# Causal masks of one megakernel: PE's mask products against GpSimd selections on the probabilities

## The chip, the cores and the metric

The kernel runs on one core of one Trainium2 chip. The metric is device time in microseconds of one execution, the median of the runs shown. The engines are PE (TensorE), DVE (VectorE), ACT (ScalarE), POOL (GpSimd) and SP (SyncE, which here issues most of the DMAs).

## The reference, cut to what matters

Eight sequences of 512 tokens with 128 channels pass through four attention layers with small networks between them. Each attention has 16 heads of 8 channels. Two of the four are causal: in the "bits" layer a query sees no later key, and the scores carry a bias that is itself a product of two small vectors per token; in the "alibi" layer a slope times the distance is added.

```python
# bits (_L0_attn_b)
scores = sips_alpha[0] * jnp.tanh(raw / sips_beta[0])
scores = scores + lam * hamming[:, None, :, :] + lat
scores = jnp.where(causal[None, None], scores, -jnp.inf)
attn = jax.nn.softmax(scores, axis=-1)
# alibi (_L1_attn_b)
att = att + _alibi_causal_mask(T, H, x.dtype)[None]
att = jax.nn.softmax(att, axis=-1)
```

The other two ("rope", "flat") attend to all 512 keys and have no mask.

## The kernel before, in words

The work is one software pipeline over 128 groups. A group is one sequence, one attention and 4 of its 16 heads; four groups in a row are a run (one sequence, one attention). Runs come in the order rope 0 to 3, bits 0 to 3, flat 0 to 3, rope 4 to 7, bits 4 to 7, flat 4 to 7, alibi 0 to 7. So there are 32 bits groups, in two stretches, and 32 alibi groups at the end.

Scores are held transposed: a tile has 128 keys on the partitions and queries along the free axis. `units(G)` cuts a group into tiles of up to 512 columns. A causal group has 11: key tile 0 with 4 units (one head, 512 queries each), key tile 1 with 4 units (one head, 384 queries), key tile 2 with 2 units (two heads of 256), key tile 3 with one unit (four heads of 128). In each head's part the first 128 queries meet the 128 keys of the tile on the diagonal, and only there is half of the square masked.

Every engine runs its own list of instructions in order, and all lists are written out by walking the same clock of ticks, 16 to a group. The constants `LAG`, `BIAS_AT`, `BIAS_LAG`, `EXP_LAG` and `PV_LAG` say how many ticks behind a unit its later steps stand in their engine's list. For a unit at tick t:

- PE, `scores` (L710 through `tile_product`): the product of keys and queries into one of three PSUM banks `ps_st`. For alibi, each head's product is followed by a second product that adds the mask: identity times `mask_kq` on the 128 diagonal columns (L1216). PE waits here until ACT has read the bank of three units before.
- ACT, `from_scores` (L1390): for alibi the exponential straight from `ps_st` into a slot of the ring `probs` (18 slots of 128x512 f32, in SBUF); for bits the tanh.
- bits only: at t+1 PE, `bias_tile` (L1182), the product of the bit vectors into a bank of `ps_max`, followed in each head by the mask product (L1184); at t+2 DVE, `exponent` (L2047), alpha times the tanh plus that bank; at t+4 ACT, `exp_in_place` (L1405).
- PE, `times_v` (L1234): probabilities times values, into `ps_o`, for one key tile (bits) or two (alibi) at once. For bits it stands 3 ticks behind the last exp of key tiles 0 to 2 (unit tick + `PV_LAG` - 3 = t+7 against t+4) and 4 behind that of key tile 3. For alibi it stands 7 and 8 ticks behind the exp. It waits on `exp_done`.

For alibi (and rope and flat) the row maxima are found ahead of this: `max_tile` on PE (L710, L707, with a mask product of its own at L1156) and `reduce_max` on DVE (L2024).

Beside this run the side chains: the layer norms, projections, output projections, small networks and routed experts of other sequences. Each has a window of ticks and a pace, and its steps are given to the engines' lists at the ticks that the planner `chain_of` works out. POOL had only such side steps before: `root` and the last quarter of a layer norm (L1447, L1449, L1456), `split_k` and `split_q` (L1462, L1464, L1466, L1468: an f32 tile cut into three bf16 parts, 4 instructions each), the mixing of the small network (L1520 to L1535), the experts (L1556 to L1596). In POOL's list a whole step is written at one tick, so its instructions stand together.

Of the kernel before, what the change touches and what calls it, by code (L numbers as in the profile page):

```python
# [8 lines left out]
BF16 = mybir.dt.bfloat16  # L9
U32 = mybir.dt.uint32  # L10
I32 = mybir.dt.int32
ALU = mybir.AluOpType
# [129 lines left out]
def setup(nc, d, w, al):  # L142
# [4 lines left out]
    def load(name, shape, src, dt=F32, needed=rest):  # L147
        t = sb(name, shape, dt)
        needed.append((t[:], src))
        w[name] = t  # L150
        return t
# [8 lines left out]

    load("ident_bf", [P, P], d.ident_bf, BF16)
    load("mask_qk", [P, P], d.mask_qk, BF16)
    load("mask_kq", [P, P], d.mask_kq, BF16)
    load("b1_wT", [P, 3 * D], d.b1_wT)
    load("a2_wqT", [P, D], d.a2_wqT)
    load("a2_wkT", [P, D], d.a2_wkT)
# [136 lines left out]
def layers(nc, d, w, x_in, mids, shareds, outs, tag):  # L303
# [23 lines left out]
    def units(G):  # L327

        if causal(kind_of(G)):
            return ([(kt, [j]) for kt in range(2) for j in range(GH)] + [(2, [0, 1]), (2, [2, 3])]  # L330
                    + [(3, [0, 1, 2, 3])])
        return [(kt, [j]) for kt in range(TT) for j in range(GH)]
# [11 lines left out]
    for t in range(16 * NG + EXP_LAG):  # L344
        unit = unit_at.get(t - EXP_LAG)
        if unit and not has_max(unit[0]):
            exp_no[unit] = len(exp_no) + 1
        unit = unit_at.get(t)
        if unit and has_max(unit[0]):
            exp_no[unit] = len(exp_no) + 1  # L350
        elif unit:
            tanh_no[unit] = len(tanh_no) + 1
    last_of = {(G, kt): max(i for i, unit in enumerate(units(G)) if unit[0] == kt)
               for G in range(NG) for kt in range(TT)}
    exps_until, most = {}, 0
# [23 lines left out]
    def visit(G):  # L379

        return 1 if kind_of(G) == "bits" else PV_KT
# [124 lines left out]
    with ExitStack() as ctx:  # L506
# [151 lines left out]
        st_ps = sem("st_ps")  # L658
        tanh_done = sem("tanh_done")
        exp_done = sem("exp_done")  # L660
        pv_done = sem("pv_done")
        o_read = sem("o_read")
        o_rden = sem("o_rden")
# [71 lines left out]
        with nc.Block() as block:  # L735
# [185 lines left out]
            def _(pe):  # L921
# [248 lines left out]
                def bias_tile(G, i):  # L1170

                    kt, heads = units(G)[i]
                    n_q, q0 = queries(G, kt), P * kt
                    if i == 0:
                        pe.wait_ge(hq_in[G % HQ_RING], 16 * NPART * (bits_no[G] // HQ_RING + 1))
                        n = no.bits[runs[groups[G][0]][1]]
                        if groups[G][1] == 0:
                            pe.wait_ge(hk_in[n % 2], 16 * (n // 2 + 1))
                    n = no.bits[runs[groups[G][0]][1]]
                    out = ring_bank(("bias", G, i))[:, 0:n_q * len(heads)]  # L1180
                    for m, j in enumerate(heads):
                        nc.tensor.matmul(out[:, n_q * m:n_q * m + n_q], hk_stack[:, n % 2, q0:q0 + P],  # L1182
                                         hq_ring[:, G % HQ_RING, T * j + q0:T * j + T], start=True, stop=False)
                        last = nc.tensor.matmul(out[:, n_q * m:n_q * m + P], w.ident_bf[:], w.mask_kq[:],  # L1184
                                                start=False, stop=True)
                    last.then_inc(ring_full, 1)

                def scores(G, i):
# [19 lines left out]
                            pe.wait_ge(tanh_done, tanh_no[before])  # L1208
                    rows = ALL_ROWS if has_max(G) else SCORE_ROWS
                    out = ps_st[:, e % SB, 0:n_q * len(heads)]  # L1210
                    masked = kind == "alibi"
                    for m, j in enumerate(heads):
                        last = tile_product(out[:, n_q * m:n_q * m + n_q], k_ring, G, j, kt, rows,
                                            along(q_ring, G, j, rows, T - n_q, T), not masked)
                        if masked:
                            last = nc.tensor.matmul(out[:, n_q * m:n_q * m + P], w.ident_bf[:], w.mask_kq[:],  # L1216
                                                    start=False, stop=True)
                    last.then_inc(st_ps, 1)

                def times_v(G, kt):  # L1220
                    r, g = groups[G]
                    kind, s, a = runs[r]
                    pe.wait_ge(exp_done, exps_until[G, kt + visit(G) - 1])
                    if kt == 0:
                        if g == 0:
                            pe.wait_ge(c.v_ev, no.qk[s, a] + 1)
# [202 lines left out]
            def _(pool):  # L1429
                g_ = nc.gpsimd  # L1430

                def late(s, i):
# [7 lines left out]
                    pool.wait_ge(c.b_split, 3)  # L1440
                    g_.tensor_tensor(b_parts[:, 2], b_rest, b_parts[:, 1], ALU.subtract).then_inc(c.b_split, 1)

                def root(s, key):

                    n = no.norm[key]
                    pool.wait_ge(c.ln_mv, n + 1)
                    g_.tensor_tensor(ve[:], mv[:, :, 1], w.eps[:, 0:TT], ALU.add).then_inc(c.var_eps, 1)  # L1447
                    pool.wait_ge(c.var_eps, n + 1)
                    g_.tensor_tensor(rstd[:], ve[:], w.neg_half[:, 0:TT], ALU.pow).then_inc(c.rstd, 1)  # L1449
# [121 lines left out]
                def expert(R, ch):  # L1571
# [21 lines left out]
                    for s in range(SLOTS):  # L1593
# [8 lines left out]
                                             "post_flat": post_flat, "ffn": ffn, "moe": moe, "gate": gate,  # L1602
                                             "expert": expert}))
                for tick in range(FIRST_TICK, ticks):
                    side.upto(tick)
                side.upto(ALL_TICKS)
            @block.vector
# [529 lines left out]
def constants():  # L2137
# [4 lines left out]
    c["ident_bf"] = np.eye(P).astype(bf)  # L2142
    above = np.triu(np.ones((P, P)), 1)
    c["mask_qk"] = (NEG * above).astype(bf)
    c["mask_kq"] = (NEG * above.T).astype(bf)
    freq = (1.0 / np.float32(10000.0) ** (np.arange(0, HD, 2, dtype=np.float32) / np.float32(HD))).astype(np.float32)
    ang = (np.arange(T, dtype=np.float32)[:, None] * freq[None, :]).astype(np.float32)
    cos = np.repeat(np.concatenate([np.cos(ang), np.cos(ang)], 1).T, H, 0).astype(np.float32)
# [83 lines left out]
```

## Time and profile before

| | |
|---|---|
| median of 3 runs | 2097.39 us (2094.68 to 2101.88) |
| the profiled execution | 2109.92 us |
| its span, first to last instruction | 2108.1 us |
| busy over the span | PE 1804.4, DVE 1623.5, ACT 1227.0, POOL 587.3 us |
| the stretches with masks moved by the change | bits, about 318 to 515 us and 1115 to 1320 us; alibi, about 1592 to 2050 us |

Durations are read from the profiled execution, which took 2109.92 us; 1.8 us of it lie outside the span of the instructions. PE's records overlap, since matmuls are pipelined: a product of 128 columns is recorded with some 0.22 us although the next one starts much earlier, so its record isn't its price. A POOL, DVE or ACT record is about what the engine was held for.

### The profile page before, as it was taken

The page shows a single profiled execution, that of the slowest core. Times are in us where ns is not written, and L with a number is a line of the kernel's source. Part 1 is how long each engine was busy: PE and PEld are TensorE (multiplying, and loading weights), DVE is VectorE, ACT ScalarE, POOL GpSimd, SP SyncE. Part 2 cuts the span into 40 slices and gives each one's busy share as a digit, 9 for nine tenths or more (in the row PEclk, how much of TensorE's full clock was granted, in tenths as well). Part 3 has the DMA queues.
Part 4 walks back from the last instruction along what each step waited for, and adds up shares of the span by engine and source line. Part 5 has one row for each costly group of instructions (what it writes and reads, how often), then busy time and mean ns, then how long its engine had stood idle before and what let it go on. Part 6 is the DMA issues. An engine that isn't in the chain of part 4 may idle for free.

```text
span 2108.1 us, 43562 instructions
## 1 busy us (share of the span) xinstructions
PE 1804.4 (86%) x15933; PEld 796.5 (38%) x15933; DVE 1623.5 (77%) x3795; ACT 1227.0 (58%) x2413; POOL 587.3 (28%) x709
## 2 busy tenths in 40 slices
PE   3998988998998889887888898998888889988884
PEld 1332324443333332232333443333334545555542
DVE  7998857888888888787766878887876767777763
ACT  0566668996665455454557997665554535554450
POOL 2332333332221122233333342222212322223203
PEclk7999999998999899999999999999999989998995
DMA  4212133342122112111133432122121312221101
GB/s 132 65 59 63 51 93 105 105 127 59 51 56 65 55 56 70 57 47 51 51 86 105 113 100 70 52 67 65 56 73 57 89 40 90 88 89 60 58 24 19
DMA packets 127800, 148.73 MB, mean 71 GB/s; under 512 B 43213, under 2 KB 104321, under 8 KB 127585
## 3 DMA queue, kind: packets, MB, share of 16 engines
q1 hardware_dynamic: 124798, 143.79, 23.2%
q0 software_dynamic: 768, 1.31, 0.4%
q8 instruction: 127, 2.08, 0.4%
q10 hardware_dynamic: 2020, 0.83, 0.2%
q14 instruction: 87, 0.70, 0.1%
HBM read 101.65 MB, written 43.71 MB: 69 GB/s over the span
## 4 chain that ended last, share of the span: by engine, by line
PE 46%; DVE 29%; ACT 10%; issue 8%; POOL 4%; DMA 2%; ACTq 0%; SPq 0%; POOLq 0%; DVEq 0%
DVE n_neg_max L2024 13%; PE n_ps_o L1234 12%; PE n_ps_st L710 5%; PE n_ps_max L710 5%; ACT w_probs L1390 4%; PE n_ps_max L966 4%; PE n_ps_max L707 3%; ACT w_probs L1405 2%; PE n_ps_st L707 2%; DVE n_o_t L2059 2%; DVE n_stats L1622 2%; PE n_ps_max L1020 1%; DVE w_probs L2047 1%; PE n_ps_max L956 1%; ACT n_xnT L1277 1%
## 5 line engine op out<-in xcount | busy, mean ns | idle before, releaser
L1390 ACT ACTIVATE w_probs<-n_ps_st 128x512 f32<-128x512 f32 (+1 forms) x1728 | 958.2, 589 | 738.0 <-PE n_ps_st L710 288.4
L2024 DVE TENSOR_REDUCE n_neg_max<-n_ps_max 128x1 f32<-128x512 f32 x1376 | 880.8, 664 | 272.5 <-PE n_ps_max L1156 98.9
L710 PE MATMUL n_ps_st<-w_q_ring,w_k_ring 98*128 98x512 bf16 (+7 forms) x1536 | 471.8, 338 | 8.7 <-ACT w_probs L1390 7.6
L1234 PE MATMUL n_ps_o<-w_probs,w_vx 128*9 128x512 f32 (+3 forms) x4096 | 449.1, 547 | 6.6 <-DVE n_o_t L2059 3.5
L710 PE MATMUL n_ps_max<-w_k_ring,w_q_ring 96*128 96x512 bf16 (+3 forms) x1024 | 345.2, 355 | 46.1 <-DVE n_neg_max L2024 22.2
L2047 DVE SCALAR_TENSOR_TENSOR w_probs<-w_probs,w_alpha,n_ps_max 128x512 f32<-128x512 f32 (+1 forms) x352 | 237.3, 685 | 79.1 <-ACT w_probs L1390 52.6
L1447 POOL TENSOR_TENSOR n_ve<-n_mv,w_eps 128x4 f32<-128x4 f32 x80 | 15.9, 199 | 826.0 <-DVE n_mv L1627 678.1
L707 PE MATMUL n_ps_max<-w_k_ring,w_q_ring 96*32 96x512 bf16 x2048 | 217.3, 402 | 27.8 <-DVE n_neg_max L2024 12.2
L1405 ACT ACTIVATE w_probs<-w_probs 128x512 f32<-128x512 f32 (+1 forms) x352 | 219.1, 622 | 5.3 <-DVE w_probs L2047 4.4
L707 PE MATMUL n_ps_st<-w_q_ring,w_k_ring 98*32 98x512 bf16 x2048 | 213.2, 398 | 0.0
L710 PEld LDWEIGHTS n_ps_st<-w_q_ring,w_k_ring 98*128 98x128 bf16 (+1 forms) x1536 | 147.2, 101 | 147.6 <-ACT w_probs L1390 51.0
L710 PEld LDWEIGHTS n_ps_max<-w_k_ring,w_q_ring 96*128 96x128 bf16 x1024 | 101.6, 100 | 241.2 <-DVE n_neg_max L2024 91.4
L1234 PEld LDWEIGHTS n_ps_o<-w_probs,w_vx 128*9 128x9 f32 x4096 | 88.9, 93 | 222.5 <-issue 166.0
L1182 PE MATMUL n_ps_max<-n_hq_ring,n_hk_stack 117*128 117x256 bf16 (+3 forms) x512 | 141.7, 309 | 3.1 <-ACT n_xnT L1277 0.9
L707 PEld LDWEIGHTS n_ps_max<-w_k_ring,w_q_ring 96*32 96x32 bf16 x2048 | 60.1, 98 | 142.1 <-DVE n_neg_max L2024 59.4
L2059 DVE STREAM_TRANSPOSE n_o_t<-n_ps_o 128x512 f32<-128x512 f32 x128 | 90.3, 705 | 26.6 <-PE n_ps_o L1234 26.4
L1216 PE MATMUL n_ps_st<-w_mask_kq,w_ident_bf 128*128 128x128 bf16 x512 | 103.1, 226 | 0.0
L1462 POOL CAST n_k_parts<-n_k 128x512 bf16<-128x512 f32 (+1 forms) x40 | 24.4, 609 | 280.7 <-ACT n_k L1317 122.4
L1184 PE MATMUL n_ps_max<-w_mask_kq,w_ident_bf 128*128 128x128 bf16 x512 | 101.9, 224 | 0.0
L1156 PE MATMUL n_ps_max<-w_mask_qk,w_ident_bf 128*128 128x128 bf16 x512 | 101.2, 223 | 0.0
L956 PE MATMUL n_ps_max<-w_ident,n_xn 128*128 128x128 f32 x256 | 43.7, 295 | 50.5 <-DVE n_xn L1633 50.2
L1449 POOL TENSOR_TENSOR n_rstd<-n_ve,w_neg_half 128x4 f32<-128x4 f32 x80 | 82.0, 1025 | 6.3
(289 smaller groups left out, 2145.7 us busy)
## 6 DMA issues: line engine op xcount, KB each, us to landing
w_q_ring<-q_scratch SPq DMA_DIRECT2D x384, 96.0 KB
w_k_ring<-k_scratch SPq DMA_DIRECT2D x96, 288.0 KB
n_hq_ring<-u_scratch SPq DMA_DIRECT2D x96, 156.0 KB
k_scratch<-n_k_parts SPq DMA_DIRECT2D x32, 384.0 KB, 3.6
q_scratch<-n_q_parts SPq DMA_DIRECT2D x32, 384.0 KB, 3.2
w_k_ring<-k_scratch SPq DMA_DIRECT2D x96, 96.0 KB
u_scratch<-n_k_parts SPq DMA_DIRECT2D x8, 288.0 KB
u_scratch<-n_k_parts SPq DMA_DIRECT2D x24, 96.0 KB
```

Of the source, the lines that this page charges most:

```text
L707: last = nc.tensor.matmul(out[32 * u:32 * u + 32], stack[:, 4 * t + u, 32 * j:32 * j + 32], moving, start=True, stop=stop)
L710: return nc.tensor.matmul(out, stack[:, j, P * t:P * t + P], moving, start=True, stop=stop)
L1156: last = nc.tensor.matmul(out[:, keys - P:keys], w.ident_bf[:], w.mask_qk[:], start=False, stop=True)
L1182: nc.tensor.matmul(out[:, n_q * m:n_q * m + n_q], hk_stack[:, n % 2, q0:q0 + P], hq_ring[:, G % HQ_RING, T * j + q0:T * j + T], start=True ...
L1184: last = nc.tensor.matmul(out[:, n_q * m:n_q * m + P], w.ident_bf[:], w.mask_kq[:], start=False, stop=True)
L1216: last = nc.tensor.matmul(out[:, n_q * m:n_q * m + P], w.ident_bf[:], w.mask_kq[:], start=False, stop=True)
L1234: last = nc.tensor.matmul(ps_o[32 * j:32 * j + HD + 1, T - n_q:T], vx[:, r % V_RING, k, GH * g + j, :], probs[unit_no[G, i] % P_RING][:, a ...
L1390: return nc.scalar.activation(probs[e % P_RING][:, 0:n], ps_st[:, e % SB, 0:n], function)
L1405: nc.scalar.activation(probs[e % P_RING][:, 0:n], probs[e % P_RING][:, 0:n], ACT.Exp).then_inc(exp_done, 1)
L2024: v.tensor_reduce(neg_max[:, n % 2, qt, heads[0]:heads[-1] + 1], ps_max[:, r % RB, 0:keys * len(heads)].rearrange("p (j k) -> p j k", k=keys),
L2047: v.scalar_tensor_tensor(out=probs[e % P_RING][:, 0:n], in0=probs[e % P_RING][:, 0:n], scalar=w.alpha[:, 0:1], in1=ps_max[:, r % RB, 0:n], ...
L2059: v.transpose(o_t[:].rearrange("p b e -> p (b e)"), ps_o[:]).then_inc(o_read, 1)
```

## The change

The mask products at L1184 (bits) and L1216 (alibi) and the constant `mask_kq` go. The probabilities of the diagonal squares are then wrong above the diagonal, and a new step on POOL, `select`, sets them to zero in place, for each unit of a causal group one instruction over all of its heads (128, 256 or 512 columns). It waits for the unit's exp and stands one tick behind it in POOL's list, ahead of the side steps of that tick. `times_v` of a causal group waits for the last selection of its key tiles in place of the exp.

```diff
-    load("mask_kq", [P, P], d.mask_kq, BF16)
...
+    select_no = {}
+    select_at = {}
+    for unit in all_units:
+        if causal(kind_of(unit[0])):
+            select_no[unit] = len(select_no) + 1
+            select_at[unit_tick(*unit) + LAG + 1 + (0 if has_max(unit[0]) else EXP_LAG)] = unit
...
                     for m, j in enumerate(heads):
-                        nc.tensor.matmul(out[:, n_q * m:n_q * m + n_q], hk_stack[:, n % 2, q0:q0 + P],
-                                         hq_ring[:, G % HQ_RING, T * j + q0:T * j + T], start=True, stop=False)
-                        last = nc.tensor.matmul(out[:, n_q * m:n_q * m + P], w.ident_bf[:], w.mask_kq[:],
-                                                start=False, stop=True)
+                        last = nc.tensor.matmul(out[:, n_q * m:n_q * m + n_q], hk_stack[:, n % 2, q0:q0 + P],
+                                                hq_ring[:, G % HQ_RING, T * j + q0:T * j + T], start=True, stop=True)
...
-                                            along(q_ring, G, j, rows, T - n_q, T), not masked)
-                        if masked:
-                            last = nc.tensor.matmul(out[:, n_q * m:n_q * m + P], w.ident_bf[:], w.mask_kq[:],
-                                                    start=False, stop=True)
+                                            along(q_ring, G, j, rows, T - n_q, T))
...
-                    pe.wait_ge(exp_done, exps_until[G, kt + visit(G) - 1])
+                    if causal(kind):
+                        pe.wait_ge(selected, select_no[G, last_of[G, kt + visit(G) - 1]])
+                    else:
+                        pe.wait_ge(exp_done, exps_until[G, kt + visit(G) - 1])
...
+                def select(G, i):
+
+                    kt, heads = units(G)[i]
+                    n = queries(G, kt)
+                    pool.wait_ge(exp_done, exp_no[G, i])
+                    diagonal = w.probs[:, unit_no[G, i] % P_RING, 0:n * len(heads)].rearrange(
+                        "p (h n) -> p h n", h=len(heads))[:, :, 0:P]
+                    g_.affine_select(out=diagonal, in_=diagonal, pattern=[[0, len(heads)], [1, P]],
+                                     compare_op=ALU.is_ge, fill=0.0, base=0, channel_multiplier=-1
+                                     ).then_inc(selected, 1)
...
                 for tick in range(FIRST_TICK, ticks):
+                    if tick in select_at:
+                        select(*select_at[tick])
                     side.upto(tick)
```

The mask product of the row maxima (L1156) stays.

## Rows read from the trace of the kernel before

**Rows 1.** The page's head and busy times: us (share of the span) xinstructions.

```profile
span 2108.1 us, 43562 instructions
PE 1804.4 (86%) x15933; PEld 796.5 (38%) x15933; DVE 1623.5 (77%) x3795; ACT 1227.0 (58%) x2413; POOL 587.3 (28%) x709
```

**Rows 2.** Stretches: us, busy of PE PEld DVE ACT POOL, PEclk, DMA share, GB/s.

```profile
318.00:515.00 197.00, 174.62 (x1657) 86.50 (x1655) 159.53 (x335) 169.33 (x355) 67.59 (x76) 0.96 0.37 104
1115.00:1320.00 205.00, 181.36 (x1751) 87.62 (x1749) 170.25 (x357) 176.61 (x370) 67.59 (x76) 0.98 0.36 98
1592.00:2050.00 458.00, 404.08 (x3606) 233.54 (x3604) 333.74 (x899) 223.57 (x431) 110.03 (x138) 0.94 0.23 68
```

**Rows 3.** Chain that ended last, shares by line: the first bits stretch, then alibi.

```profile
by line: ACT w_probs L1390 16.7%; issue 14.8%; ACT w_probs L1405 12.0%; DVE w_probs L2047 6.4%; PE n_ps_st L710 5.3%; PE n_ps_o L1234 4.5%; PE n_ps_max L1182 4.4%; PE n_ps_max L1020 3.1%; PE n_ps_max L966 3.0%; PE n_ps_max L1054 2.3%; PE n_
...
by line: PE n_ps_o L1234 11.8%; issue 9.5%; DVE n_neg_max L2024 8.7%; PE n_ps_st L710 8.5%; PE n_ps_max L710 8.1%; PE n_ps_st L1216 3.4%; PE n_ps_max L1156 3.1%; PE n_ps_max L966 2.6%; DMA n_x<-out_a 2.4%; PE n_ps_max L1079 1.9%; PE n_ps_ma
```

**Rows 4.** The chain from 1850 to 1866 us: shares, then one piece (start, us).

```profile
by line: PE n_ps_o L1234 20.9%; PE n_ps_max L710 20.3%; PE n_ps_st L710 20.0%; PE n_ps_st L1216 8.7%; PE n_ps_max L966 8.4%; PE n_ps_max L1156 7.3%; PE n_ps_max L1020 6.8%; PE n_ps_max L979 5.9%; PE n_ps_max L1165 2.0%; PE n_ps_max L1008 2.
...
1854.39 0.06 PE n_ps_st L1216
```

**Rows 5.** Groups by form, alibi's mask product: busy us, mean ns | idle before.

```profile
L1216 PE MATMUL n_ps_st<-w_mask_kq,w_ident_bf 128*128 128x128 bf16 x512 | 103.1, 226 | 0.0
```

**Rows 6.** Groups by form, POOL over the whole span.

```profile
L1456 POOL TENSOR_SCALAR n_xn<-n_x,n_mv,n_rstd 128x128 f32<-128x128 f32 x48 | 38.6, 804 | 5.0
L1528 POOL TENSOR_TENSOR n_mid<-n_mid,n_xnT 128x512 f32<-128x512 f32 x16 | 20.4, 1278 | 1.3
L1462 POOL CAST n_k_parts<-n_k 128x512 bf16<-128x512 f32 x32 | 19.5, 609 | 263.1 <-ACT n_k L1317 122.4 <-DVE n_k L1761 84.0 <-ACT n_k L1312 56.7
L1447 POOL TENSOR_TENSOR n_ve<-n_mv,w_eps 128x4 f32<-128x4 f32 x80 | 15.9, 199 | 826.0 <-DVE n_mv L1627 678.1 <-DVE n_mv L1866 147.9
```

**Rows 7.** Groups of POOL in the first bits stretch, 318 to 515 us.

```profile
L1520 POOL TENSOR_TENSOR n_act_a<-n_xnT 128x512 f32<-128x512 f32 x4 | 4.1, 1036 | 14.6 <-ACT n_xnT L1277 14.6
...
L1462 POOL CAST n_q_parts<-n_q 128x512 bf16<-128x512 f32 x3 | 1.8, 613 | 0.0
...
L1447 POOL TENSOR_TENSOR n_ve<-n_mv,w_eps 128x4 f32<-128x4 f32 x8 | 1.6, 202 | 76.0 <-DVE n_mv L1627 76.0
```

**Rows 8.** Timeline of POOL around one pair of splits (start us, us).

```profile
417.05 0.61 POOL L1462 CAST n_k_parts<-n_k 128x512 bf16<-128x512 f32 x1 [5.90 <-ACT n_k L1317]
...
420.77 0.62 POOL L1462 CAST n_q_parts<-n_q 128x512 bf16<-128x512 f32 x1
...
423.39 1.16 POOL L1468 TENSOR_TENSOR n_q_parts<-n_q_rest,n_q_parts 128x512 bf16<-128x512 f32 x1
```

**Rows 9.** Timeline of ACT in the same stretch, bits.

```profile
420.58 0.52 ACT L1405 ACTIVATE w_probs<-w_probs 128x384 f32<-128x384 f32 x1
...
422.47 0.64 ACT L1405 ACTIVATE w_probs<-w_probs 128x512 f32<-128x512 f32 x1
...
425.98 0.52 ACT L1390 ACTIVATE w_probs<-n_ps_st 128x384 f32<-128x384 f32 x1
```

**Rows 10.** Timeline of PE there: values' products of key tiles 1, 2; then scores.

```profile
421.66 0.83 PE L1234 MATMUL n_ps_o<-w_probs,w_vx 128*9 128x384 f32 x8
...
423.52 0.62 PE L1234 MATMUL n_ps_o<-w_probs,w_vx 128*9 128x256 f32 x8
...
424.36 0.33 PE L710 MATMUL n_ps_st<-w_q_ring,w_k_ring 96*128 96x384 bf16 x1
```

**Rows 11.** Timeline in alibi: a group's last exp on ACT, then its product on PE.

```profile
1852.49 0.60 ACT L1390 ACTIVATE w_probs<-n_ps_st 128x512 f32<-128x512 f32 x1 [1.06 <-PE n_ps_st L1216]
...
1858.30 0.84 PE L1234 MATMUL n_ps_o<-w_probs,w_vx 128*9 128x256 f32 x16
```

**Rows 12.** Groups by form: one line of DVE with two SBUF inputs, for q and for k.

```profile
L1761 DVE TENSOR_TENSOR n_q<-n_act_a,n_act_b 128x512 f32<-128x512 f32 x8 | 7.4, 928 | 0.3
L1761 DVE TENSOR_TENSOR n_k<-n_act_a,n_act_b 128x512 f32<-128x512 f32 x8 | 5.5, 692 | 0.3
```

More of the change, by code:

```diff
@@ L660, in layers @@
         exp_done = sem("exp_done")
+        selected = sem("selected")
         pv_done = sem("pv_done")
@@ L1210, in scores @@
                     out = ps_st[:, e % SB, 0:n_q * len(heads)]
-                    masked = kind == "alibi"
                     for m, j in enumerate(heads):
                         last = tile_product(out[:, n_q * m:n_q * m + n_q], k_ring, G, j, kt, rows,
-                                            along(q_ring, G, j, rows, T - n_q, T), not masked)
-                        if masked:
-                            last = nc.tensor.matmul(out[:, n_q * m:n_q * m + P], w.ident_bf[:], w.mask_kq[:],
-                                                    start=False, stop=True)
+                                            along(q_ring, G, j, rows, T - n_q, T))
                     last.then_inc(st_ps, 1)
@@ L2144, in constants @@
     c["mask_qk"] = (NEG * above).astype(bf)
-    c["mask_kq"] = (NEG * above.T).astype(bf)
     freq = (1.0 / np.float32(10000.0) ** (np.arange(0, HD, 2, dtype=np.float32) / np.float32(HD))).astype(np.float32)
```

## The prediction, made blind

> **What bounds the kernel now.** I read the head of the page first, then the busy times of the three stretches in which the change acts, then the chain of waits there, and last single timelines. The head [rows 1] shows PE at 86% and POOL at 28%: work goes from the fullest engine to the emptiest. That is an average over stages, so the stretches decide [rows 2]. In bits ACT is busy 169.33 of 197 us (86%) and 176.61 of 205: each unit passes through ACT twice, as tanh and as exp. PE shows 89%, but its records overlap. In alibi PE shows 404 of 458 us (88%), DVE 73%, ACT 49%. The chain agrees [rows 3]: in the first bits stretch ACT's two lines lead with 16.7% and 12.0%; in alibi PE's lines lead, and the mask product L1216 itself holds 3.4%. Where alibi runs unhindered PE is the whole chain and L1216 has 8.7% of it, in pieces of 0.06 us [rows 4]. That, not the recorded mean of 226 ns [rows 5], is the price of one mask product on PE. So alibi is PE's stage, bits is ACT's stage, and what PE saves counts in alibi first.
>
> **Part 1, what goes from PE in alibi.** There are 512 products (16 in each of 32 groups) at 0.06 us, 31 us of PE's time. On the path lie 3.4% of 458 us, that is 15.6 us [rows 3]; the rest stands beside other waits, DVE's row maxima above all (8.7% of the same chain). Those come next where PE gets shorter, so I take 14. Ends: 8 and 25, a little short of all 31.
>
> **Part 2, what goes from PE in bits.** Again 512 products and 31 us of PE. L1184 isn't among the printed shares of the chain, so it has less than the smallest whole one, 2.3% of 197 us: under 4.5 us a stretch, under 9 in both [rows 3]. With ACT leading I take 4. Ends: 0 and 9.
>
> **Part 3, what one selection costs.** No row of this trace shows one. POOL's nearest rows [rows 6]: 4 columns with two inputs take 199 ns (L1447) and a cast of 512 columns, one input, takes 609 (L1462), so the line through them gives 0.30 us for 128 columns, 0.40 for 256, 0.61 for 512. The line to the slowest two-input row (L1528, 1278 for 512) gives 0.46, 0.73 and 1.28. The tensor-scalar row takes 804 for 128 columns (L1456). A selection reads one tensor, like the cast, but has to count an index and compare it for each element. I take the middle of the two lines, 0.38, 0.57 and 0.95; the ends are the cast's line and L1456. A causal group has 8, 2 and 1 of them: 5.1 us, and 328 us over 64 groups. In a bits stretch of 16 groups that is 82 us on top of 67.59 [rows 2], so POOL goes from 34% to about 75%; in alibi from 24% to 60%.
>
> The Trainium skill (GPSIMD Engine Reference, Engine selection) holds one-input work on this engine to run at roughly line rate. The cast agrees with that and L1456, also one tensor in, doesn't; by the rule the sum of part 4 would move towards the first rival.
>
> **Part 4, what waits for POOL in bits.** This is the term that decides. A product with the values (L1234) is 3 ticks behind the last exp of key tiles 0 to 2. A bits group takes 197 / 16 = 12.3 us, so a tick is 0.77 us and the distance 2.3 us, most of which PE already uses up by running ahead of ACT: the product at 421.66 starts 0.56 us after the exp that ends at 421.10 [rows 9, 10]. Into this gap goes a selection, on an engine that runs its list in order and holds whole steps of the side chains. The largest is a pair of splits, one block of 7.5 us, from 417.05 to 424.55 [rows 8]. Now with selections in tick order: the k split holds POOL until 420.77; three selections of key tile 1 follow, to 421.9, so the product of 421.66 is 0.3 us late; the q split follows for 3.78 us, to 425.7; two selections of two heads each follow, to 426.8, and with 0.1 for the hand-over the product of 423.52 starts at 426.9, 3.4 us late. Behind it on PE stand the scores of 424.36 (0.84 us later, record 0.33) [rows 10], ready at 428.1, for which ACT started its tanh at 425.98 [rows 9]. ACT is so 2.1 us late, and ACT is the path. A stretch has three such pairs (the q cast counts 3 [rows 7]): 6 x 2.1 = 12.6 us, and about 2.4 more for the split of the bit vectors that follows one pair in each stretch: 15. The mixing of the small network (4 in a stretch [rows 7], steps of up to 2.3 us) holds a product for less than half as long; I take 0.5 us each, 4 in all. That mixing has PE waiting for it already, and each now has a selection or two in front of it: 8 x 0.5 = 4 us. Ends for this part, 23 us in all: 6 (PE's lead absorbs most) and 45.
>
> **Part 5, what waits for POOL in alibi.** The group's last exp ends at 1853.09 and its product starts at 1858.30 [rows 11]. A selection and one split (3.8 us) fit into these 5.2 us, so the product itself costs nothing; without that cover a pair would cost what it costs in bits. But POOL's own steps are links of side chains, and each can find one selection ahead of it: 2 us, ends 0 and 8.
>
> **Part 6, the rest at nothing.** One load of 32 KB on SP's queue goes, ahead of the first group, where a few dozen others stay. A slot of `probs` is used again 18 units later, more than a group, so a product 3 us late frees it in time. DVE has one line here with two inputs from SBUF that takes 928 ns for q and 692 for k [rows 12], and it is q's that runs while POOL splits k. Selections will meet such instructions of DVE, one a group in the output step: 64 x 0.24 us at most, 15 us of DVE's time, beside PE or ACT; I take 0 and keep 5 for the range. The Trainium skill (GPSIMD Engine Reference, Key points) says that the two engines share their way to SBUF, with contention where DVE has two SBUF inputs. That speaks against the change, and the two rows agree.
>
> **The sum.** -14 - 4 + 15 + 4 + 4 + 2 = +7 us on the profiled execution, 2109.92 us, whose span is 2108.1. That execution is 12.5 us (0.6%) over the median of the runs shown, 2097.39; the difference set on the median gives 2104 us.
>
> **Rivals.**
> *PE's lead absorbs the wait (faster).* If a selection costs what the cast's line says and a pair costs ACT 0.5 us, the sum is -18 + 3 + 2 + 1 = -12, 2085 us. It decides where a product is held for less than what PE's lead covers, 3.4 - 2.1 = 1.3 us by the example. For it: PE is up to three score banks ahead of ACT, and POOL is idle for two thirds of these stretches [rows 2]. Against it: the pair above outlasts these banks.
> *POOL fills up in bits (slower).* At the two-input line a group costs 3.7 + 1.5 + 1.3 = 6.4 us and POOL is busy 85% there. A pair costs 2.7 us, and the norm steps (8 in a stretch [rows 7], 0.5 us each) and mixings (1.5 each) now hold products too: 16 for the pairs, 2 for the bit vectors, 8, 12 and 6 in front of the mixings make 44; with -14 - 4 + 2 that is +28, 2125 us.
> *POOL is the bound (slower still).* At L1456's price each instruction takes 0.80, or 12.9 us a group if it goes with the columns. With 4.2 us of side work POOL has 13 to 17 us in a group of 12.3, and the kernel takes 2140 us or far more. For it: L1456 shows that one tensor in doesn't make POOL fast.
> *It does nothing.* The masks lie in PE's gaps and the selections in POOL's: 2097 us.
>
> **How the numbers follow.** Chances: my sum 0.40 (2097 to 2113), the lead absorbs it 0.30 (2078 to 2091), POOL fills up 0.18 (2113 to 2140), POOL is the bound 0.07, nothing 0.05. The predicted time is that of the likeliest, 2104; its own range is 2097 to 2113. The range 2080 to 2140 leaves out the far part of the first rival and the third, less than 2 in 10. A measurement of this kernel tells about 0.3% (6.3 us) from no change. Faster by more is the first rival and a little: 0.32. Within: half of the forecast and the case of nothing: 0.24. Slower: the rest, 0.44.
>
> **What would show it.** POOL's page would have a new line with 704 instructions; its mean says which line of part 3 holds. In alibi L1216 is gone and the stretch is some 12 us shorter; if it isn't, part 1 fails. In bits PE waits for POOL's selection ahead of L1234, in total some tens of us, at the pairs of splits above all, and the two stretches are together some 20 us longer; if PE waits there and ACT's gaps don't grow, part 4 fails. A selection over 0.6 us for 128 columns, or POOL waiting on its own code, would make all of this wrong.

## The result and the profile after

| | before | after |
|---|---|---|
| median (lowest to highest) | 2099.64 us, 4 runs (2094.68 to 2118.99) | 2166.35 us, 4 runs (2152.91 to 2169.89) |
| the profiled execution | 2109.92 us | 2152.91 us |
| its span | 2108.1 us | 2151.2 us |

The ratio is 1.0294 with an interval of 1.0226 to 1.0363: the change makes the kernel about 62 us slower (the two medians differ by 67). After's profiled execution is the lowest of its four and before's lies 10 us over its median, so the two traces differ by only 43 us. Two further executions of before, beside the experiments, took 2497 and 4118 us and are left out of all ratios.

Head and busy times of after, from the page (the same lines as [rows 1]):

```profile
span 2151.2 us, 42218 instructions
...
PE 1770.9 (82%) x14909; PEld 741.5 (34%) x14909; DVE 1633.9 (76%) x3795; ACT 1224.2 (57%) x2413; POOL 820.7 (38%) x1413
```

PE lost the 1024 products, POOL gained 704 instructions and 233 us, and the span grew. No engine but POOL has become fuller (28 to 38%); the others wait more. POOL's groups by form show what a selection costs:

```profile
L1453 POOL TENSOR_SCALAR_AFFINE_SELECT w_probs<-w_probs 128x128 f32<-128x128 f32 x512 | 148.2, 299 | 301.8 <-ACT w_probs L1408 154.3 <-ACT w_probs L1393 145.8
L1463 POOL TENSOR_TENSOR n_rstd<-n_ve,w_neg_half 128x4 f32<-128x4 f32 x80 | 82.2, 1028 | 6.3
L1453 POOL TENSOR_SCALAR_AFFINE_SELECT w_probs<-w_probs 128x256 f32<-128x256 f32 x128 | 52.5, 416 | 55.2 <-ACT w_probs L1393 32.1 <-ACT w_probs L1408 22.2
L1453 POOL TENSOR_SCALAR_AFFINE_SELECT w_probs<-w_probs 128x512 f32<-128x512 f32 x64 | 41.1, 642 | 12.1 <-ACT w_probs L1408 5.6 <-ACT w_probs L1393 5.2
```

The price is 0.30, 0.42 and 0.64 us for 128, 256 and 512 columns, which is the cheap end of the prediction's part 3. So the loss isn't that a selection itself is slow.

The stretches of after in the view of [rows 2]: both bits stretches from their first tanh to the next stage's first exp, then the first seven of alibi's eight runs (columns: us, busy PE PEld DVE ACT POOL, PEclk, DMA share, GB/s):

```profile
317.00:559.00 242.00, 191.12 (x1685) 79.60 (x1687) 180.24 (x366) 184.68 (x382) 131.70 (x257) 0.89 0.32 88
1129.00:1366.00 237.00, 185.39 (x1678) 78.35 (x1677) 178.71 (x366) 182.79 (x381) 128.19 (x253) 0.93 0.31 85
1630.00:2050.00 420.00, 348.90 (x2753) 189.72 (x2752) 308.39 (x825) 192.02 (x381) 206.83 (x438) 0.90 0.24 72
```

With the same bounds the stretches of before last 220.7, 214.5 and 412.3 us at a PEclk of 0.95, 0.98 and 0.94. Bits is 21 and 23 us longer, as much as the whole difference of 43 us (alibi's seven runs are 8 us longer, the rest of the kernel some 10 us shorter). ACT does the same work in it and falls from 83 and 85% to 76 and 77%; POOL stands at 54%, far from full. The granted clock is lower in all three.

PE's waits in the two bits stretches, the longest in total (us in total, times, longest):

```profile
PE n_ps_o L1237 <- POOL w_probs L1453: 31.4, 25, 3.4
PE n_ps_max L1049 <- POOL n_mid L1542: 4.7, 2, 2.5
...
PE n_ps_o L1237 <- POOL w_probs L1453: 35.6, 26, 3.9
PE n_ps_max L1060 <- POOL n_act_b L1549: 3.3, 3, 1.2
```

Here is the new wait. Over all releasers PE waits 50.6 us in the first stretch, where it waited 24.0 before. One of the 25 holds, on the timelines of POOL, ACT and PE (start us, us, [idle before]):

```profile
416.71 0.20 POOL L1461 TENSOR_TENSOR n_ve<-n_mv,w_eps 128x4 f32<-128x4 f32 x1 [1.41 <-DVE n_mv L1643]
416.99 1.03 POOL L1463 TENSOR_TENSOR n_rstd<-n_ve,w_neg_half 128x4 f32<-128x4 f32 x1
418.12 0.85 POOL L1470 TENSOR_SCALAR n_xn<-w_x,n_mv,n_rstd 128x128 f32<-128x128 f32 x1
418.94 1.62 POOL L1453 TENSOR_SCALAR_AFFINE_SELECT w_probs<-w_probs 128x128 f32<-128x128 f32 x4
```

```profile
415.71 0.52 ACT L1408 ACTIVATE w_probs<-w_probs 128x384 f32<-128x384 f32 x1 [0.29 <-DVE w_probs L2063]
...
420.76 0.60 ACT L1393 ACTIVATE w_probs<-n_ps_st 128x512 f32<-128x512 f32 x1 [1.51 <-PE n_ps_st L716]
```

```profile
416.04 0.38 PE L716 MATMUL n_ps_st<-w_q_ring,w_k_ring 96*128 96x512 bf16 x1
419.30 0.83 PE L1237 MATMUL n_ps_o<-w_probs,w_vx 128*9 128x384 f32 x8 [2.88 <-POOL w_probs L1453]
420.06 0.39 PE L1188 MATMUL n_ps_max<-n_hq_ring,n_hk_stack 117*128 117x512 bf16 x1
420.29 0.38 PE L716 MATMUL n_ps_st<-w_q_ring,w_k_ring 96*128 96x512 bf16 x1
```

The exp on which the product depends ends at 416.23. POOL is then in a norm step: it has been waiting for DVE's `n_mv`, runs three instructions, and comes to the selection only at 418.94. The product at 419.30 is 2.88 us late, the next scores stand behind it and come at 420.29, and ACT, which has no further bank of scores to read, stands for 1.51 us. It is the prediction's mechanism link by link; but the step in front is a norm, not a pair of splits. In the first stretch 79 of 176 selections start more than 0.15 us after their exp has ended; call these held. Together they are held for 86.4 us of the stretch (overlaps counted once), and in 62 of these POOL is busy with side steps: 26 us of splits (L1476 to L1482), 21 of mixings (L1534 to L1549) and 15 of norms (L1461, L1463, L1470).

The chain of waits in that stretch, where ACT's two lines led before [rows 3], is now PE's:

```profile
by line: PE n_ps_o L1237 11.5%; issue 8.8%; PE n_ps_max L1188 7.8%; PE n_ps_st L716 7.4%; POOL w_probs L1453 5.7%; ACT w_probs L1393 4.3%; DVE w_probs L2063 4.0%; ACT w_probs L1408 3.8%; PE n_ps_max L713 3.3%; POOL n_rstd L1463 2.6%; POOL n
```

### The profile page after: what moved, and what is told of

Its sections match the earlier page's. It is cut to its first block, busy times and chain, and to the rows that moved or that the text cites. A ratio compares the mean times of both kernels' runs of the same rounds, so it can differ in the third digit from the quotient of the medians.

```text
span 2151.2 us, 42218 instructions
## 1 busy us (share of the span) xinstructions
PE 1770.9 (82%) x14909; PEld 741.5 (34%) x14909; DVE 1633.9 (76%) x3795; ACT 1224.2 (57%) x2413; POOL 820.7 (38%) x1413
## 4 chain that ended last, share of the span: by engine, by line
PE 44%; DVE 30%; POOL 10%; issue 6%; ACT 6%; DMA 3%; ACTq 0%; SPq 0%; POOLq 0%; DVEq 0%
DVE n_neg_max L2040 14%; PE n_ps_o L1237 12%; PE n_ps_st L716 5%; PE n_ps_max L716 5%; PE n_ps_max L972 4%; PE n_ps_max L713 3%; ACT w_probs L1393 2%; DVE n_stats L1638 2%; PE n_ps_st L713 2%; DVE n_o_t L2075 2%; POOL w_probs L1453 2%; PE n_ps_max L1188 2%; PE n_ps_max L962 1%; PE n_ps_max L1026 1%; POOL n_rstd L1463 1%
## 5 line engine op out<-in xcount | busy, mean ns | idle before, releaser
L1393 ACT ACTIVATE w_probs<-n_ps_st 128x512 f32<-128x512 f32 (+1 forms) x1728 | 944.9, 585 | 781.8 <-PE n_ps_st L716 549.8
L716 PE MATMUL n_ps_max<-w_k_ring,w_q_ring 96*128 96x512 bf16 (+3 forms) x1024 | 349.9, 359 | 50.1 <-DVE n_neg_max L2040 23.4
L1453 POOL TENSOR_SCALAR_AFFINE_SELECT w_probs<-w_probs 128x128 f32<-128x128 f32 (+2 forms) x704 | 238.8, 352 | 369.1 <-ACT w_probs L1393 183.1
L1408 ACT ACTIVATE w_probs<-w_probs 128x512 f32<-128x512 f32 (+1 forms) x352 | 211.6, 601 | 5.4 <-DVE w_probs L2063 4.8
L1461 POOL TENSOR_TENSOR n_ve<-n_mv,w_eps 128x4 f32<-128x4 f32 x80 | 16.0, 200 | 476.7 <-DVE n_mv L1643 391.6
L1476 POOL CAST n_k_parts<-n_k 128x512 bf16<-128x512 f32 (+1 forms) x40 | 24.4, 610 | 190.1 <-DVE n_k L1777 82.9
L1463 POOL TENSOR_TENSOR n_rstd<-n_ve,w_neg_half 128x4 f32<-128x4 f32 x80 | 82.2, 1028 | 6.3
L713 PEld LDWEIGHTS n_ps_st<-w_q_ring,w_k_ring 98*32 98x32 bf16 x2048 | 59.5, 98 | 62.8 <-issue 27.1
```

The costliest lines, as they stand in the source:

```text
L713: last = nc.tensor.matmul(out[32 * u:32 * u + 32], stack[:, 4 * t + u, 32 * j:32 * j + 32], moving, start=True, stop=stop)
L716: return nc.tensor.matmul(out, stack[:, j, P * t:P * t + P], moving, start=True, stop=stop)
L1393: return nc.scalar.activation(probs[e % P_RING][:, 0:n], ps_st[:, e % SB, 0:n], function)
L1408: nc.scalar.activation(probs[e % P_RING][:, 0:n], probs[e % P_RING][:, 0:n], ACT.Exp).then_inc(exp_done, 1)
L1453: g_.affine_select(out=diagonal, in_=diagonal, pattern=[[0, len(heads)], [1, P]], compare_op=ALU.is_ge, fill=0.0, base=0, channel_multipli ...
```

## The experiments

Three theories stood at the start. **W**: selections stand behind whole side steps of POOL, and PE, then ACT, wait for them in bits. **K**: PE without its mask products is granted a lower clock, and that is the loss. **L**: any instruction between exp and product costs PE the lead that it has over ACT, whatever stands in front of it.

The table gives for each kernel the median, the ratio to the kernel before on the same chip with its 95% interval, and from its one trace: the length of both bits stretches together, PE's waits in them (those on the selection in brackets, all lines of the view of waits added up), the length of alibi's first seven runs, PE's waits there, and the time in these seven runs that the trace's clock records show at the lower of the clock's two levels (1.2 GHz; the other is 2.4).

| kernel | median us | ratio | bits us | waits | alibi us | waits | at 1.2 GHz |
|---|---|---|---|---|---|---|---|
| before | 2099.64 | | 435.2 | 47.6 (0) | 412.3 | 49.2 | 51 |
| after | 2166.35 | 1.0294 [1.0226, 1.0363] | 479.9 | 101.5 (67.0) | 420.5 | 70.9 | 82 |
| e1_neither | 2100.11 | 0.9989 [0.9955, 1.0024] | 431.9 | 64.0 (0) | 420.7 | 63.9 | 96 |
| e2_both | 2174.30 | 1.0359 [1.0310, 1.0407] | 482.3 | 83.9 (55.9) | 431.8 | 60.2 | 79 |
| e6_alibi_only | 2115.35 | 1.0077 [1.0049, 1.0104] | 429.2 | 48.3 (0) | 428.0 | 74.1 | 96 |
| e7_bits_only | 2153.14 | 1.0243 [1.0186, 1.0301] | 482.6 | 100.9 (65.9) | 414.2 | 48.1 | 61 |
| e8_mask_twice | 2108.76 | 1.0030 [1.0005, 1.0055] | 434.2 | 34.0 (0) | 413.8 | 40.0 | 27 |
| e4_split_spread | 2152.03 | 1.0245 [1.0191, 1.0298] | 466.5 | 91.2 (54.3) | | | |
| e9_all_spread | 2145.64 | 1.0180 [1.0126, 1.0235] | 456.2 | 88.0 (45.4) | | | |
| e10_short_side_steps | 2098.82 | 0.9983 [0.9961, 1.0005] | 427.7 | 69.5 (38.3) | 423.1 | 71.4 | 92 |
| e11_before_short_side_steps | 2073.77 | 0.9855 [0.9815, 0.9896] | 417.3 | 39.8 (0) | 408.1 | 50.8 | 41 |
| e3_pv_later | 2193.87 | 1.0450 [1.0393, 1.0507] | 466.1 | 77.1 (3.0) | | | |
| e5_before_pv_later | 2172.64 | 1.0344 [1.0280, 1.0408] | 454.2 | 59.3 (0) | | | |
| e12_alibi_select_late | 2111.62 | 1.0048 [1.0022, 1.0074] | 428.7 | 49.8 (0) | 425.7 | 73.1 | 89 |

Lengths of one and the same stage differ between traces: bits lasts 428.7 to 435.2 us in the three kernels that leave it as it was, alibi's seven runs 420.5 and 428.0 in the two with the same code there. Differences under some 7 us are therefore read from the medians or left open.

**Each half of the change by itself.** e7 makes the change in bits alone, e6 in alibi alone.

```diff
-        if causal(kind_of(unit[0])):
+        if kind_of(unit[0]) == "bits":
...
+                    masked = kind == "alibi"
```

> Selections in bits alone; alibi keeps its mask products and has no selection. Theory W: both bits stretches are longer by 40 to 50 us together, alibi is as before, 2140 to 2160 us in all. If the loss of the change were spread over the whole kernel by a lower clock, this would take about half of it, 2115 to 2135 us.

> Selections in alibi alone; the bit biases keep their mask product on PE and bits has no selection. If bits holds the whole loss (theory W with the clock beside it), this takes 2093 to 2110 us, with bits as before (about 221 and 215 us) and alibi within 10 us of 516, its gain of 15 us of products eaten by the lower clock. If alibi's selections cost time as well, 2115 us or more.

Measured: +51 us for bits (2.43% of 2102), +16 for alibi (0.77%). Together that is the whole change: the halves add up, and three quarters lie in bits.

**The products and the selections apart.** e1 has neither, so it leaves the masking of the scores out; e2 has both; e8 has every product twice and no selection.

```diff
-                    if tick in select_at:
-                        select(*select_at[tick])
```

> The changed kernel without the selections and without the wait for them: neither engine masks alibi's scores and the bit biases (that part of the computation is left out; the masks of the row maxima stay), and times_v waits for the exp as before. Theory W (in bits PE is held at times_v by selections that stand in POOL's list behind whole side steps, and that is the whole loss): the two bits stretches are 0 to 9 us shorter than before, alibi 8 to 25 us shorter, 2075 to 2090 us in all. Rival K (the granted clock of TensorE falls because PE has fewer products to do, and that eats the gain and makes the loss): bits spends as long at the lower clock level as in the changed kernel (52 and 34 us against 24 and 8 before), alibi about 136 us against 105, no stage gets shorter, 2095 us or more.

```diff
+                        last = nc.tensor.matmul(out[:, n_q * m:n_q * m + P], w.ident_bf[:], w.mask_kq[:],
+                                                start=False, stop=True)
```

> Both at once: the mask products stay on PE and the selections run on POOL and are waited for, so each score is masked twice. Theory W: bits loses as much as in the changed kernel or some us more, 40 to 55 us over both stretches; alibi loses 0 to 15 us; 2140 to 2170 us in all, and bits shows the lower clock for as long as the changed kernel does, because PE is held there. Rival K: with PE's products back the clock in bits is that of before (24 and 8 us at the lower level), bits loses under 15 us, 2095 to 2115 us.

```diff
+                        nc.tensor.matmul(out[:, n_q * m:n_q * m + P], w.ident_bf[:], w.mask_kq[:],
+                                         start=False, stop=False)
```

> The kernel before with each of the 1024 mask products on PE given out twice (the mask is added twice, which changes no probability). No selections. Theory of a fixed price (each product on PE's path costs its 0.06 us, as the prediction's parts 1 and 2 had it): alibi 12 to 31 us longer, bits 0 to 9, 2112 to 2135 us, clock as before (0.943 in the middle of its runs). Rival, the clock pays it back (as the run without masks and selections had 0.929 and no gain): the mean granted clock is 0.95 or more, and the time within 8 us of before.

e2 keeps all products and loses the same in bits, 482.3 us against 479.9. So K falls as the cause of the loss there. But e1 is no faster than before: without 1024 products and with nothing in their place the kernel takes the same time, where parts 1 and 2 promised 18 us less (a ratio of 0.991, outside the interval). And e8, with 1024 products more, costs 6 us (0.30%), 0.006 us for each, a tenth of the 0.06 at which the chain shows one [rows 4]. Where the rest of their time goes can be seen from the two runs of alibi for which the clock is full in all three traces, runs 3 and 4 of 0 to 7 (view of stretches, columns as above; before, e1, e8, with 128, no and 256 mask products):

```profile
1774.90:1877.20 102.30, 93.78 (x902) 54.86 (x901) 81.08 (x219) 56.32 (x107) 24.53 (x32) 1.00 0.28 87
```

```profile
1767.30:1867.00 99.70, 87.11 (x774) 47.23 (x773) 81.67 (x219) 54.55 (x108) 24.56 (x32) 1.00 0.29 89
```

```profile
1761.80:1867.40 105.60, 99.50 (x1030) 63.22 (x1029) 81.57 (x219) 57.60 (x107) 24.51 (x32) 1.00 0.28 84
```

At a full clock 128 products fewer save 2.6 us and 128 more cost 3.3: 0.020 and 0.026 us each, or 10 to 13 us for the 512 of alibi, which is about what part 1 took. PEclk is 1.00 in these three rows; over the seven runs it isn't. The lower level holds for 27 us with the products twice, 51 with them once, 96 without them: the 10 us saved are given back in the other runs, where the clock is lower. Runs 0, 5 and 6 show it: they have 20, 25 and 29 us at the lower level in e1 for 14, 14 and 7 in before, and last 2.7, 2.7 and 6.3 us longer. PE's waits have the same order as the lower level, 40.0, 49.2 and 63.9 us. Over whole executions the median of the granted clock is 0.948 with the products twice, 0.940 to 0.942 with them once and 0.929 without them.

These traces are single executions, e8's the fastest of its ten and e1's one of its slower ones, but all executions together say the same. In those of the kernel before, 49 beside the experiments, the mean clock lies between 0.926 and 0.948, and 0.01 less of it goes with some 15 us more. Set against a straight line through those of the same chip, e1 lies 18 us under the kernel before and e8 19 us over it: at the same clock a product is worth some 0.018 us (an estimate), near the price at a full clock. Whether the lower clock makes PE's waits longer or the waits lower the clock, no run tells apart.

The Trainium skill (TensorE: Matmul & The Clock Gate, What's actually happening) says that a gate passes half or all of PE's clock, by how busy PE has been lately. The trace agrees: 27, 51 and 96 us at the lower level in the order of PE's load.

**What holds the selections in bits.** e4 cuts each split into its four instructions and gives them out at different ticks, so that selections can pass between them; e9 does the same to the norms and the mixings. e10 runs the splits and the mixings on 4 columns in place of all after the first time, which leaves the rest of that computation out, and e11 does that to the kernel before, as its control.

```diff
-                def split(src, rest_, out, sem_, first, done):
+                def split(src, rest_, out, sem_, first, done, at):
...
+                    yield at + 0.9
```

> The changed kernel with POOL's splits (4 instructions, 3.7 us in one step) given out over four ticks, so that selections can go in between; nothing else is changed. Theory W with the splits as the main block, as the prediction had it: bits regains 10 to 20 of its 45 us, what is left belongs to the mixing of the small network and the norms; 2125 to 2150 us. If the splits are not the main block, under 5 us come back. Rival K: no change from the changed kernel.

```diff
+                    yield at + 0.5
...
+                    yield 1.9
...
+                    yield 3.7
```

> The changed kernel with all of POOL's longer side steps given out over several ticks: the splits as in the run with spread splits, and the norms and the mixing of the small network one instruction at a time, so that a selection waits for one instruction at most. Theory W (the selections' place behind whole side steps): bits regains more than the 13 us of the spread splits, 25 us or more of the 45, 2125 to 2148 us in all. Rival L (any selection between exp and times_v costs PE its lead, however free POOL is): no more than the spread splits gave, 2148 to 2160 us.

```diff
+                    if first > 0:
+                        src, rest_, out = src[:, 0:4], rest_[:, 0:4], out[:, :, 0:4]
...
+                    few = T if n == 0 else 4
```

> The changed kernel with POOL's splits and mixings working on 4 of the 512 columns after the first time (the other columns keep older values, so this part of the computation is left out), all waits kept: POOL's blocks of 6 to 11 us in bits shrink to 2 us. To be compared with the same shortening in the kernel before. Theory W: bits is less than 12 us longer over both stretches than in that control, and the whole 5 to 25 us longer (alibi's share stays). Rival L: bits is 30 us or more longer than in the control, the whole 45 us or more.

> The control: the kernel before, masks on PE, with POOL's splits and mixings on 4 of the 512 columns after the first time (the rest of that computation is left out). PE waits for the mixing in places, so some us less than before: 2060 to 2100 us. No theory hangs on it by itself.

Bits shrinks from 479.9 us to 466.5 with the splits spread, 456.2 with all spread, and 427.7 with short steps, where the control has 417.3. So the change costs bits 45 us as it stands and 10 us when the steps in front of the selections are short: W carries some three quarters of the loss. Short steps also take work off POOL. Spreading keeps POOL's work, and gives back 24 of the 45 us; a selection there still finds single instructions in front of it. In e9's first stretch 76 selections are held, for 1.22 us each in the mean, where after has 79 at 1.91 us and e10 36 at 1.23 us. e4 and e9 have no control of their own, so what the spreading itself costs stays open. PE's waits on the selection in e10's first bits stretch:

```profile
PE n_ps_o L1237 <- POOL w_probs L1453: 19.5, 23, 2.9
```

Almost as many of PE's waits are left (23 for 25), but they are shorter. What holds the selections now is above all the norm step, which e10 doesn't shorten (15.2 of the 17.5 us in which POOL is busy with side steps while a selection is held), so even of the 10 us not all speaks for L. In the median e10 is 25 us over its control; 10 of these lie in bits, the rest in alibi.

**More room for the product.** e3 sets `PV_LAG` to 13 in the changed kernel, three ticks later, and e5 in the kernel before.

```diff
-PV_LAG = 10
+PV_LAG = 13
```

> The changed kernel with PV_LAG 13 in place of 10: times_v and what follows it stand 3 ticks later in every engine's list, so that a selection held behind a side step has 3 ticks more. Theory W: two thirds or more of bits' loss of 45 us comes back, 2095 to 2130 us. Rival K: bits keeps its loss, 2145 us or more. A third way, that POOL has too much to do in bits as a whole (132 of 242 us busy, so no sign of it yet), would also keep the loss, with POOL busy without gaps.

> The control for the run with PV_LAG 13: the kernel before, masks on PE, with PV_LAG 13 in place of 10 and nothing else. If the later place of times_v is itself dear (later outputs, later projections, PE's order), this takes 2130 us or more, and the two bits stretches together are 10 us or more longer than before. If it is free, it takes 2095 to 2110 us, and the 31 us that bits still lost with PV_LAG 13 belong to the selections though PE hardly waits for them there.

PE's wait on the selection is almost gone: over the whole of e3 these two lines are left, with PEld's wait beside other work.

```profile
PEld n_ps_o L1237 <- POOL w_probs L1453: 24.5, 57, 2.2
PE n_ps_o L1237 <- POOL w_probs L1453: 3.0, 2, 1.8
```

Against its own control the change then costs bits 12 us in place of 45, as W says, and again some three quarters come back. But the later product by itself costs 70 us, in the kernel before as well (2172.64 against 2102). That is why e3 lies far over the 2095 to 2130 us expected of it, and why this is no remedy.

**Alibi.** e12 is e6 with the selections three ticks later.

```diff
-            select_at[unit_tick(*unit) + LAG + 1 + (0 if has_max(unit[0]) else EXP_LAG)] = unit
+            select_at[unit_tick(*unit) + LAG + 4] = unit
```

> Selections in alibi alone, 4 ticks behind the exp's in POOL's list in place of 1 (times_v is 7 ticks behind). With 1 tick the alibi-only kernel took 2115 us, 13 over before. If its loss is that POOL's side steps stand behind selections that still wait for their exp, most of the 13 us come back: 2097 to 2106 us. If the loss is the lower clock after PE's products went, or POOL's time as such, it stays at 2110 us or more.

e6 is 16 us over before and 15 over e1, while PE's waits there show none on a selection. For e12 most of the loss was expected back; it gives back a third (0.77 to 0.48%), the two intervals overlap, and PE now waits 4.0 us for selections. One piece of the loss can be read in the second run of alibi. e6, timelines of POOL, DVE and PE:

```profile
1652.20 0.54 POOL L1456 TENSOR_SCALAR_AFFINE_SELECT w_probs<-w_probs 128x128 f32<-128x128 f32 x2
1654.01 0.29 POOL L1456 TENSOR_SCALAR_AFFINE_SELECT w_probs<-w_probs 128x128 f32<-128x128 f32 x1 [1.27 <-ACT w_probs L1396]
1654.25 0.61 POOL L1479 CAST n_q_parts<-n_q 128x512 bf16<-128x512 f32 x1
...
1657.96 1.71 POOL L1456 TENSOR_SCALAR_AFFINE_SELECT w_probs<-w_probs 128x128 f32<-128x128 f32 x6
1659.85 1.12 POOL L1573 DMA_INDIRECT n_e_xg<-mid_a,w_gather_idx  x1 [0.18 <-issue]
...
1667.13 0.48 DVE L1935 BATCH_NORM_STATS2 n_e_stats<-n_e_xg 128x6 f32<-128x128 f32 x2 [5.09 <-DMA n_e_xg<-mid_a,w_gather_idx]
...
1669.66 0.48 PE L1104 MATMUL n_ps_max<-w_ident,n_e_xn 128*128 128x128 f32 x1 [4.93 <-DVE n_e_xn L1945]
```

The same gather and the same product in e1, without selections:

```profile
1651.39 1.11 POOL L1567 DMA_INDIRECT n_e_xg<-mid_a,w_gather_idx  x1 [0.17 <-issue]
...
1661.93 0.44 PE L1103 MATMUL n_ps_max<-w_ident,n_e_xn 128*128 128x128 f32 x2 [0.40 <-DVE n_e_xn L1937]
```

A selection at the head of POOL's list waits 1.27 us for its exp, the splits and the experts' gather stand behind it, and nine selections of 2.5 us are in front of the gather in all: 3.8 us. The gather lands late, DVE waits 5.09 us for it, and PE 4.93 us where it waited 0.40. e12 cuts that to 3.0, after itself has 4.8. So some 4.5 of the 15 us are the gather's, read off the traces and not tried by itself. Alibi's first run is 5 us longer as well (68.8 against 63.4 us) and has 34 us at the lower level in e6, 20 in e1. But the clock can't be the whole loss: over the seven runs both kernels have 96 us at the lower level, and the medians of the clock are 0.928 and 0.929. What the other 10 us are stays open.

## Why the prediction was wrong

The forecast was 2104 us with a range to 2140, the measured time 2166. Slower was the likeliest direction of the forecast and came true, by another sum.

- **Part 3, a selection's price: too high, and harmless.** Taken 0.38, 0.57 and 0.95 us, measured 0.30, 0.42 and 0.64, the line of the cast [rows 6]. The two rivals that rested on dearer selections (POOL fills up, POOL is the bound) are out by their condition: POOL has 54% in bits. The Trainium skill's rule of one input at roughly line rate (GPSIMD Engine Reference, Engine selection) agrees with these rows (0.64 us for a selection of 512 columns, 0.61 for the cast); what the prediction drew from it, a smaller part 4, did not follow.
- **Part 4, bits waiting for POOL: the mechanism right, the size wrong.** 23 us taken, ends 6 and 45; measured 51 by itself (e7), about 45 to 54 in the traces. The chain of causes is as described, and e10 with e11 shows that the side steps in front of the selections make most of it. The step that failed is the list of what holds a product. Splits were counted at 15 us, mixings at 8, norms at nothing; of the 62 us for which side steps hold selections, splits make 42%, mixings 34% and norms 24%. Shared out over the 51 us in that way, an estimate, splits come to 21, mixings to 17 and norms to 12: of the 28 us that were missing, 12 are the norms put at nothing, and the two terms that were counted were too small by 6 and 9. A norm holds for 2.1 us (L1461, L1463, L1470 in a row), and longer where it waits for DVE at the head of the list; rows for all three lines were in the trace of before. Even with that list the sum would have been short of one term, the clock: PE's time at the lower level in the two stretches rose from 31 to 86 us. It comes with the waiting and not with the missing products, since e2, which has them all, shows 76; how much of the 51 us it makes, no run sets apart. (What that does to a product shows in e6's trace: from the start of a mask product of the row maxima to that of the next instruction it is 0.11 us at 1646.28, at the lower level, and 0.06 at 1664.18.)
- **Part 1, alibi's products: the price right, its counting wrong.** -14 us taken; at a full clock the traces give -10, but over the kernel e1 shows nothing gained. The step that failed is "so I take 14", which lets the saved time stand with the clock unchanged. The rows that it read show a PEclk of 0.94 [rows 2], and it used that for nothing. The sign it named, alibi some 12 us shorter, isn't there: 420.5 us against 412.3, with the selections' own cost in it.
- **Part 2, the products in bits: too small to tell.** -4 us taken; e1's two stretches are 431.9 us, within the 428.7 to 435.2 of kernels with unchanged bits.
- **Part 5, alibi's side chains: the mechanism right, too small.** 2 us, ends 0 and 8; measured 15 (e6 against e1). The product indeed doesn't wait, and POOL's links do. The step that failed is "each can find one selection ahead of it": in the one link read, nine stood ahead of a gather. What was missed as well is that a selection standing ahead of its exp holds POOL's list while it waits, and that two more engines wait for the gather's landing. That explains 4.5 of the 15 us.
- **Part 6, the rest at nothing: right as far as DVE's records show.** Contention would have made them longer. Added up from alibi's first exp to the end they are 417.9 us in e1, 419.3 in e6 and 422.9 in e12, and in both bits stretches 397.2 in e1 and 400.9 in after: 1 to 5 us a stage, on an engine that is not the path, where 5 us were kept in the range. The way to SBUF that the Trainium skill (GPSIMD Engine Reference, Key points) calls shared by the two engines cost little here.
- **The rivals.** "PE's lead absorbs the wait" had two conditions. The cheap selection was met; that a pair of splits costs ACT only 0.5 us was not: spreading the splits alone gives back 13 us in bits (e4), where six pairs at 0.5 make 3. "POOL fills up" had 44 us in bits with the norms and mixings in it, which was the better list at the wrong price: POOL is busy 54% and not 85%. No rival had the clock in it. The range ended 26 us short. Nothing from parts 1 and 2 with the upper ends of parts 4 and 5 makes 2097 + 45 + 8, 2150, and with what these two measured, 51 and 15, it makes 2163.

No version here that keeps the whole computation beats the kernel before. The idea has nothing to win as it stands: e1, which pays nothing for the masks, takes the same time.

## What to carry to other kernels

Before work is taken from an engine to save time, ask what that engine does with the time: if it only waits longer, its clock may take back what it saved, so cost removed matmuls with the PEclk column beside them. When a latency-bound step is put into the list of an engine that holds whole side steps, count every side step there is, its waits for other engines too, and not only the longest. A step that waits at the head of a list also holds everything behind it, transfers above all.

## What the runs showed of the hardware

- A mask product more or less moved the whole kernel by 0.000 to 0.006 us, though the chain shows it at 0.06 and a stretch at full clock at 0.020 to 0.026: with 2048, 1024 and no products the clock's mean is 0.948, 0.940 to 0.942 and 0.929.
- A selection with a compare per element in place costs 0.30 us for 128 columns and 0.89 ns for each further one (642 less 299 ns over 384): about what a cast takes (L1476, 610 ns for 512). In the same list a power of 128x4 elements takes 1028 ns (L1463), more than three selections of 128 columns.
